# Second layer with samples on the partitions, third layer as a multiply-and-add on VectorE

### Which function is being tuned?

```python
e = jnp.stack([tbl_0[ids[:, 0]], ..., tbl_26[ids[:, 26]]], axis=1)      # 512 x 27 x 128
z = _L0_rec_ref(e, 27)                                                   # 351 products of pairs
h = jnp.concatenate([z, dense_ctx], axis=1)                              # 512 x 367
h = jnp.maximum(h @ W_top1 + b_top1, 0.0)                                # 512 x 512
h = jnp.maximum(h @ W_top2 + b_top2, 0.0)                                # 512 x 256
y = h @ W_top3                                                           # 512 x 1
```

### Which lines change?

The second layer takes `h1` as the stationary operand and `w2` as the moving one, so a chunk's sums are 128 samples by 256 units in one PSUM bank. Its bias, now spread over all partitions by the load, is laid in the bank first: by a ScalarE copy for the first three chunks, by a matmul with a row of ones for the last. The third layer is one VectorE instruction that takes the maximum with zero, multiplies by the weights along the row and adds up. The result has one value on each partition; it is written out in two transfers, three chunks and then one. In the last chunk the second half of chunk 2's second layer stands ahead of `zt`, and the second part of `zt` goes to a bank of `ps_acc`.

```diff
-        steps += [("zt", 0, 0)]
+        steps += [("bias", 0), ("zt", 0, 0)]
...
-                  ("products", 1, 0), ("compact", 1, 0), ("second", 0, 1)]
+                  ("products", 1, 0), ("compact", 1, 0), ("second", 0, 1), ("dot", 0)]
         turns(2)
-        steps += [("zt", 1, 0), ("last", 0), ("first", 1, units[0:2], all_tiles), ("gram", 2, 0), ("first", 1, units[2:3], all_tiles),
+        steps += [("zt", 1, 0), ("bias", 1), ("first", 1, units[0:2], all_tiles), ("gram", 2, 0), ("first", 1, units[2:3], all_tiles),
...
-        steps += [("gram", 2, 2), ("second", 1, 0), ("gram", 2, 3), ("products", 2, 0), ("compact", 2, 0), ("second", 1, 1)]
+        steps += [("gram", 2, 2), ("second", 1, 0), ("gram", 2, 3), ("products", 2, 0), ("compact", 2, 0), ("second", 1, 1), ("dot", 1)]
         turns(1)
-        steps += [("zt", 2, 0), ("last", 1), ("first", 2, units, all_tiles)]
+        steps += [("zt", 2, 0), ("bias", 2), ("first", 2, units, all_tiles)]
...
-        steps += [("products", 3, 0), ("products", 3, 1), ("compact", 3, 0), ("zt", 3, 0), ("second", 2, 1),
-                  ("first", 3, units[:2], all_tiles[:1]), ("compact", 3, 1), ("zt", 3, 1),
+        steps += [("products", 3, 0), ("products", 3, 1), ("compact", 3, 0), ("second", 2, 1), ("bias", 3), ("zt", 3, 0),
+                  ("first", 3, units[:2], all_tiles[:1]), ("compact", 3, 1), ("zt", 3, 1), ("dot", 2),
                   ("first", 3, units[2:], all_tiles[:1]), ("first", 3, units, all_tiles[1:]),
-                  ("second", 3, 0), ("second", 3, 1), ("last", 2), ("last", 3)]
+                  ("second", 3, 0), ("second", 3, 1), ("dot", 3)]
...
-                sp.dma_start(b2[:], b_top2.rearrange("(m p) -> p m", p=P)).then_inc(w_in, 16)
-                sp.dma_start(w3[:], w_top3.rearrange("(m p) o -> p (m o)", p=P)).then_inc(w_in, 16)
-            sp.wait_ge(acc_read, len(numbered))
-            sp.dma_start(y.rearrange("b o -> o b"), y_row[:]).then_inc(y_out, 16)
-            sp.wait_ge(y_out, 16)
+            sp.dma_start(b2[:], b_top2.rearrange("(o n) -> o n", o=1).to_broadcast([P, N2])).then_inc(w_in, 16)
+            sp.dma_start(w3[:], w_top3.rearrange("n o -> o n").to_broadcast([P, N2])).then_inc(w_in, 16)
+            with nc.allow_non_contiguous_dma(reason="results, one value per partition"):
+                for c0, c1 in ((0, CH - 1), (CH - 1, CH)):
+                    sp.wait_ge(dot_done, c1)
+                    sp.dma_start(y[c0 * P:c1 * P, :].rearrange("(c p) o -> p (c o)", p=P), y_sb[:, c0:c1]).then_inc(y_out, 16)
+            sp.wait_ge(y_out, 32)
...
+            def second_bias(r):
+                if r < len(ranges) - 1:
+                    return
+                pe.wait_ge(acc_read, number["first", r - 1, M1 - 1] + 1)
+                pe.matmul(second_sum(r), ones[:], b2[0:1, :], start=True, stop=False, skip_group_check=True)
+
+            def second_layer(r, i):
                 b0, bn = ranges[r]
...
+                if i == 0 and r < len(ranges) - 1:
+                    pe.wait_ge(bias_ready, r + 1)
+                for m in range(M1 // 2 * i, M1 // 2 * (i + 1)):
+                    pe.wait_ge(acc_read, number["first", r, m] + 1)
+                    last = pe.matmul(second_sum(r), h1[:, m, b0:bn], w2[:, m, :], start=False, stop=(m == M1 - 1),
+                                     skip_group_check=True)
+                if i == 1:
+                    last.then_inc(sum_done, 1)
...
+            def dot(r):
+                dve.wait_ge(sum_done, r + 1)
+                dve.scalar_tensor_tensor(h2[:, r, :], second_sum(r), 0.0, w3[:], ALU.max, ALU.mult, accum_out=y_sb[:, r:r + 1]
+                                         ).then_inc(dot_done, 1)
...
+            def second_bias(r):
+                if r == len(ranges) - 1:
+                    return
+                if r == 0:
+                    act.wait_ge(w_in, weight_count)
+                if r > 0:
+                    act.wait_ge(dot_done, r)
+                copy(second_sum(r), b2[:]).then_inc(bias_ready, 1)
```

More of the change, by code:

```diff
@@ L155, in build @@
         w2 = sb("w2", [P, M1, N2])
-        w3 = sb("w3", [P, M2])
+        w3 = sb("w3", [P, N2])
         b1 = sb("b1", [P, M1])
-        b2 = sb("b2", [P, M2])
+        ones = sb("ones", [1, P])
+        b2 = sb("b2", [P, N2])
         h1 = sb("h1", [P, M1, B])
-        h2 = sb("h2", [P, M2, B])
-        y_row = sb("y_row", [1, B])
+        h2 = sb("h2", [P, CH, N2])
+        y_sb = sb("y_sb", [P, CH])
         ps_emb = psum("ps_emb", [P, 2, BANK])
@@ L195, in build @@
         y_out = sem("y_out")
+        bias_ready = sem("bias_ready")
+        sum_done = sem("sum_done")
+        dot_done = sem("dot_done")
         w1_zero = sem("w1_zero")
@@ L297, in build @@
         for what, *which in steps:
-            if what in ("second", "last"):
-                numbered.append((what, *which))
-            elif what == "look" and which[2] == vq[which[0]]:
+            if what == "look" and which[2] == vq[which[0]]:
                 numbered.append(("look", which[0]))
@@ L344, in _ @@
                     sp.dma_start(w2[:, m, :], w_top2[m * P:(m + 1) * P, :]).then_inc(w_in, 16)
-            with nc.allow_non_contiguous_dma(reason="biases and last weights, one value per partition"):
+            with nc.allow_non_contiguous_dma(reason="first biases, one value per partition"):
                 sp.dma_start(b1[:], b_top1.rearrange("(m p) -> p m", p=P)).then_inc(w_in, 16)
-                sp.dma_start(b2[:], b_top2.rearrange("(m p) -> p m", p=P)).then_inc(w_in, 16)
-                sp.dma_start(w3[:], w_top3.rearrange("(m p) o -> p (m o)", p=P)).then_inc(w_in, 16)
-            sp.wait_ge(acc_read, len(numbered))
-            sp.dma_start(y.rearrange("b o -> o b"), y_row[:]).then_inc(y_out, 16)
-            sp.wait_ge(y_out, 16)
+            sp.dma_start(b2[:], b_top2.rearrange("(o n) -> o n", o=1).to_broadcast([P, N2])).then_inc(w_in, 16)
[5 more added lines that the diff above has]
+            sp.wait_ge(y_out, 32)
         @block.gpsimd
@@ L384, in first_sum, with second_sum @@
             return (ps_emb, ps_gram)[m // 2][:, m % 2, 0:n]
+        def second_sum(r):
+            return (ps_bc[:] if r < len(ranges) - 1 else ps_acc[:, 0, :])[:, 0:N2]
         @block.tensor
@@ L494, in turn_products @@
                     pe.wait_ge(zt_ready, KT * c)
+                else:
+                    pe.wait_ge(acc_read, number["first", c - 1, M1 - 1] + 1)
                 for g in parts[c][i].tiles:
                     a, b = tiles[g]
-                    last = pe.transpose((ps_z, ps_bc)[i][0:b - a, g * P:(g + 1) * P], zc[:, c, a:b], ident)
+                    last = pe.transpose((ps_z[:], ps_acc[:, 1, :])[i][0:b - a, g * P:(g + 1) * P], zc[:, c, a:b], ident)
                 last.then_inc(zt_done, 1)
@@ L516, in first_layer @@
                         last.then_inc(acc_done, 1)
-            def second_layer(r, m2):
-                b0, bn = ranges[r]
[L520 to L540, removed]
+            def second_bias(r):
[4 more added lines that the diff above has]
+            def second_layer(r, i):
+                b0, bn = ranges[r]
+                if i == 0 and r < len(ranges) - 1:
[6 more added lines that the diff above has]
+                    last.then_inc(sum_done, 1)
             pe.wait_ge(init_done, 1)
@@ L544, in _ @@
             take = {"ids": broadcast_ids, "ids_turn": turn_ids, "look": look_up, "turn": turn_rows, "gram": gram, "zt": turn_products,
-                    "first": first_layer, "second": second_layer, "last": last_layer}
+                    "first": first_layer, "bias": second_bias, "second": second_layer}
             main = nc.bb_map["main"]
@@ L624, in copy_zt @@
                     a, b = tiles[g]
-                    dve.tensor_copy(zt[0:b - a, g, c * P:(c + 1) * P], (ps_z, ps_bc)[i][0:b - a, g * P:(g + 1) * P]
+                    dve.tensor_copy(zt[0:b - a, g, c * P:(c + 1) * P], (ps_z[:], ps_acc[:, 1, :])[i][0:b - a, g * P:(g + 1) * P]
                                     ).then_inc(zt_ready, 1)
+            def dot(r):
+                dve.wait_ge(sum_done, r + 1)
+                dve.scalar_tensor_tensor(h2[:, r, :], second_sum(r), 0.0, w3[:], ALU.max, ALU.mult, accum_out=y_sb[:, r:r + 1]
+                                         ).then_inc(dot_done, 1)
             dve.memset(warm[:], 0.0).then_inc(init_done, 1)
@@ L630, in _ @@
                 dve.memset(ids_f[:, :, r0 + NF:r0 + Q], 0.0)
+            dve.memset(ones[:], 1.0)
             dve.memset(ps_gram[:], 0.0).then_inc(init_done, 1)
@@ L643, in _ @@
                                   ).then_inc(wide_rows, 1)
-            take = {"parts": low_part, "hot": make_hot, "turn": copy_rows, "products": products, "zt": copy_zt}
+            take = {"parts": low_part, "hot": make_hot, "turn": copy_rows, "products": products, "zt": copy_zt, "dot": dot}
             for what, *which in steps:
@@ L728, in _ @@
```

(2 more changed lines are left out.)

### Where does the old version spend its time?

How to read it: one execution, slowest core, us unless ns; L and a number is a source line. 1 busy time by engine, 2 the same in 40 slices (tenths; PEclk the granted TensorE clock), 3 DMA queues, 4 the chain that set the end, 5 groups by cost and what they waited for, 6 DMA issues and landing times.

```text
span 102.3 us, 3578 instructions
## 1 busy us (share of the span) xinstructions
PE 94.3 (92%) x1520; PEld 78.5 (77%) x1520; DVE 63.9 (63%) x135; ACT 60.1 (59%) x118; POOL 63.9 (63%) x67
## 2 busy tenths in 40 slices
PE   6978999999999999999779999999999969995992
PEld 6825688888688888867578798998688859985980
DVE  4779999999999999987988072204700092207100
ACT  5269878998796997777774128211635233513352
POOL 6577887777777777778777777777777770000000
PEclk9999999999999999999999999999999999999999
DMA  2898869999998899952212221222212221000000
GB/s 52 233 285 189 245 164 226 236 276 250 224 249 223 183 265 246 204 102 61 67 32 63 63 58 43 64 63 55 59 51 59 56 53 32 6 0 6 0 0 1
DMA packets 7605, 12.13 MB, mean 119 GB/s; under 512 B 3840, under 2 KB 4480, under 8 KB 7590
## 3 DMA queue, kind: packets, MB, share of 16 engines
q1 hardware_dynamic: 5462, 7.77, 30.3%
q0 software_dynamic: 1984, 4.07, 16.8%
q10 hardware_dynamic: 144, 0.07, 0.3%
HBM read 11.90 MB, written 0.00 MB: 116 GB/s over the span
## 4 chain that ended last, share of the span: by engine, by line
PE 83%; DVE 9%; DMA 2%; issue 2%; ACT 1%; ACTq 0%
PE ps_acc L428 42%; PE ps_gram L483 12%; PE ps_acc L513 9%; PE ps_emb L464 6%; PE ps_acc L527 6%; DVE z L613 3%; DMA ids_sb<-in_ids 2%; PE ps_acc L538 2%; DVE zc L376 2%; PE ps_z L497 2%; PE ps_emb L513 2%; DVE hot L598 1%; DVE hot L585 1%; PE ps_gram L513 1%; ACT id_row L668 1%
## 5 line engine op out<-in xcount | busy, mean ns | idle before, releaser
L362 POOL DMA_INDIRECT emb<-in_tbl,ids_sb x62 | 62.3, 1005 | 19.9 <-issue 18.3
L428 PE MATMUL ps_acc<-hot,hi 125*128 125x512 f32 (+1 forms) x100 | 39.4, 394 | 1.1 <-DVE hot L598 0.9
L428 PE MATMUL ps_acc<-hot,lo 125*128 125x512 f32 (+1 forms) x100 | 37.9, 381 | 0.0
L598 DVE TENSOR_SCALAR hot<-id_row,cst 125x1024 fp32r<-125x1024 f32 x39 | 27.8, 766 | 0.8 <-ACT id_row L668 0.8
L428 PEld LDWEIGHTS ps_acc<-hot,hi 125*128 125x128 f32 x100 | 18.8, 188 | 5.8 <-issue 1.6
L428 PEld LDWEIGHTS ps_acc<-hot,lo 125*128 125x128 f32 x100 | 18.7, 188 | 3.1 <-DVE lo L570 0.4
L652 ACT ACTIVATE emb_t<-ps_acc 128x512 f32<-128x512 f32 (+1 forms) x12 | 14.2, 1180 | 5.9 <-PE ps_acc L428 5.9
L652 ACT ACTIVATE hi<-table 125x1024 fp32r<-125x1024 f32 (+2 forms) x14 | 13.8, 986 | 5.1 <-DMA table<-in_tbl 5.1
L613 DVE STREAM_TRANSPOSE z<-ps_gram 128x832 f32<-128x832 f32 (+2 forms) x5 | 4.4, 875 | 18.2 <-PE ps_gram L483 18.2
L570 DVE TENSOR_TENSOR lo<-table,hi 125x1024 fp32r<-125x1024 f32 (+2 forms) x14 | 15.3, 1096 | 0.5 <-ACT hi L652 0.4
L483 PE MATMUL ps_gram<-emb_t 128*27 128x27 f32 x1024 | 12.5, 192 | 1.4 <-issue 1.4
(11 more groups left out here) (51 smaller groups left out, 61.5 us busy)
## 6 DMA issues: line engine op xcount, KB each, us to landing
table<-in_tbl SPq DMA_DIRECT2D x8, 448.0 KB
table<-in_tbl SPq DMA_DIRECT2D x2, 560.0 KB
emb<-in_tbl,ids_sb POOLq DMA_INDIRECT x62, 4.3
table<-in_tbl SPq DMA_DIRECT2D x4, 224.0 KB
w<-in_W_top SPq DMA_DIRECT2D x4, 128.0 KB
table<-in_tbl SPq DMA_DIRECT2D x8, 52.0 KB
table<-in_tbl SPq DMA_DIRECT2D x2, 65.0 KB
table<-in_tbl SPq DMA_DIRECT2D x4, 26.0 KB
```

Of the source, the lines that this page charges most:

```text
L362: pool.indirect_dma_start(emb[:, t % ES, s, :], None, tables[f], bass.IndirectOffsetOnAxis(ap=index, axis=0)).then_inc(rows_in[t], 16)
L428: return pe.matmul(ps_acc[:, n % 2, b0:B], part[0:VP, n % PR, q, :], hot[0:VP, slot(n, q), q % IW, b0:B], start=(q == 0 and part is hi), s ...
L598: dve.tensor_scalar(hot[0:VP, slot(n, q0), k0:k1, b0:B], id_row[0:VP, n % IR, k0:k1, b0:B], row, None, ALU.is_equal).then_inc(hot_ready, 1)
```

### How fast was the old version?

| what | value |
|---|---|
| time, median of 3 runs | 103.6 us (102.78 to 103.74) |
| the profiled execution | 104.1 us, of which the span is 102.3 us |
| granted TensorE clock | tenths 9 in all 40 slices (1.0 as a mean, the 2.4 GHz level) |
| busy: TensorE / VectorE / ScalarE | 94.3 us (92%) / 63.9 us (63%) / 60.1 us (59%) |
| the chain that ended last, by engine | PE 83%, DVE 9%, DMA 2%, issue 2%, ACT 1% |
| the same from 60 us on, by line | L513 22.1%, L483 21.5%, L527 13.5%, L613 6.6%, L538 4.9% |

### Did it help?

The kernel now needs 6.6% more time.

| | before | after |
|---|---|---|
| time, median of 10 runs | 103.47 us | 111.8 us |
| ratio after/before, 95% interval | | 1.0658 (1.0583 to 1.0733) |
| span of the profiled execution | 102.3 us | 110.0 us |
| end of the last computing instruction | 100.67 us (100.40 + 0.27) | 100.94 us (100.86 + 0.08) |
| from there to the end of the span | 1.63 us | 9.06 us |

The change makes the kernel about 7% slower.

The account below looks back on a forecast made before the run. The prediction took the last third as a serial chain between TensorE and VectorE, beside which TensorE work is free. Terms +0.7 - 1.3 + 0.3 = -0.3 us gave 103.3 us, set at 103.2 for a shorter instruction stream; range 102.3 to 104.2.

Parts of the forecast that it names:

- the term for the output: Output transfer: one contiguous row becomes 128 separate 4-byte values; issue 0.50 us against 0.27 us, later landing, together +0.3 us.
- The stated way to a slower kernel: Output and middle chunks: scattered writes land over 1 us later, multiply-and-add takes 0.6 us; about 104.8 us.
- The two middle chunks: Chunks 1 and 2: the multiply-and-add delays the zt copy, nothing is gained on TensorE; together +0.7 us.
- the missing gap on VectorE: Chunk 2: VectorE passes from row copy to zt copy without idling, so the multiply-and-add delays zt by its whole length.
- the free filler: Middle chunks, TensorE: the third layer's matmuls only covered the zt copy, so removing them gains nothing.
- the 0.22 us that were read as a wait for `zt`: Middle chunks: the first layer still waited 0.22 us for zt despite the third layer's matmuls.
- The last chunk: Last chunk: moved work fills TensorE's wait, a shorter second layer and one closing VectorE instruction; together -1.3 us.
- The end of it: Last chunk: second layer 1.84 to about 1.75 us; the 1.39 us behind it become about 0.5 us.
- the 0.35 us from the half of the second layer that was moved: Last chunk: half of chunk 2's second layer moves into TensorE's 1.36 us wait for zc, saving about 0.35 us.
- The two terms of the layers: Middle chunks at +0.7 us and last chunk at -1.3 us.

### Why was the prediction wrong?

**The main cause: results written to memory in separate 4-byte pieces land 5 to 8 us late.** The kernel after computes its last value at 100.94 us, 0.27 us later than the kernel before, and then needs 9.06 us to the end of its span where the kernel before needed 1.63 us. With the output alone put back to a contiguous row the kernel took 104.64 us where the kernel before took 105.21 us on that chip; with the scattered output alone put into the kernel before it took 112.06 us, one run, against at most 106.37 us in seven runs without it. It is the size of the pieces, and not their number, the spread over partitions or gaps between them: 128 values of 4 bytes, written alone to neighbouring places from 128 partitions, landed 6.7 us after the issue, 128 pieces of 16 bytes 1.6 us after it, and 512 neighbouring values of 4 bytes from one single partition still took 6.9 us (one run each). In the writes from 128 partitions the packets are not the slow part, since they are through the DMA engines within 1.3 us of the issue; what is slow is the time until the landing is reported. From one partition the packets alone took 3.4 us, so only the last 3.5 us of the 6.9 us are that time. What happens in that time no run shows, and as a piece is as short where it is read as where it is written, the runs do not tell the two ends of the transfer apart. The Trainium skill, page "DMA: Bandwidth & Descriptors", section "Anatomy of one DMA — SWDGE (gpsimd) path", says that a transfer's semaphore fires only when the last byte is confirmed in the target memory; the 7.5 us without a packet fit that, here on the SP queue.

**The failed step is the term for the output.** The prediction took the price of scattering from the issue of a load (0.50 us against 0.27 us), added a guess for the landing and put +0.3 us. It measured +7.43 us. No row of the kernel before showed a scattered write landing, and a load's issue says nothing of it. The stated way to a slower kernel named the right mechanism, writes that land later, and was too small by a factor of seven ("over 1 us", 104.8 us in all).

**The two middle chunks were put at +0.7 us and cost nothing.** The prediction let the new multiply-and-add delay the copy of `zt` by 0.42 us in chunk 2 and 0.28 us in chunk 1, and let nothing be gained where the third layer leaves TensorE. From the start of packing to the first layer's start chunk 1 went from 1.85 us to 1.79 us, chunk 2 from 1.87 us to 1.93 us. Both halves of the step were off. The chain of the kernel before in chunk 2:

```profile
83.70 0.55 PE ps_z L497 x3
84.25 0.53 PE ps_acc L538 x4
84.78 2.93 PE ps_acc L513 x24
```

The copy of `zt` began at 84.28 us, just when TensorE's turn of `zc` had ended (84.25 us), so the missing gap on VectorE did not show that VectorE held it up. And the durations of VectorE's instructions overlap: the multiply-and-add lasts 0.42 us, but the next copy starts 0.34 us behind it, and that copy's successor after 0.60 us, not 0.69 us. Counted from the start of packing, the copy of `zt` starts only 0.03 us later in chunk 1 (1.43 to 1.46 us) and 0.14 us later in chunk 2 (1.45 to 1.59 us). The first layer, for its part, used to start when TensorE had finished the third layer of the chunk before (84.25 + 0.53 = 84.78 us in the chain), so that layer was not the free filler it was taken for; the 0.22 us that were read as a wait for `zt` are the wait of the weight load. Without that layer the first layer starts 0.33 and 0.34 us behind the start of the copy of `zt`, where it was 0.42 us in both chunks. The gain and the delay are about equal.

**The last chunk was put at -1.3 us and gave -0.98 us from the start of packing to the output's issue (8.08 to 7.10 us).** The end of it came as said: the second layer took 1.74 us (1.75 forecast), and from its end to the issue passed 0.49 us instead of 1.39 us. Of the 0.35 us from the half of the second layer that was moved only 0.08 us came: with the bias matmul, 0.62 us in the chain where 0.43 us was forecast, it holds the turn of `zc` back, to 0.81 us after the start of packing instead of 0.56 us, and the first layer starts 1.51 us after that start instead of 1.59 us.

The two terms of the layers were thus off in opposite directions: together -0.6 us was forecast, and -0.99 us came.

**The eleventh table's landing was not in the prediction.** The kernel after reached its first transpose of products 1.26 us later in the profiled execution. The loads that are now spread over all partitions are not shown to do it: with them moved behind all tables the table came no sooner (45.60 us), and with them in place it came at 42.49 us in another run. The two traces with the old layers had it at 44.07 and 44.75 us, five of the six with the changed layers at 45.43 to 46.13 us and the sixth at 42.49 us. What moves it, and whether the change has a part in it, stays open.

So the layers are faster: from the first transpose of products to the last computing instruction the six traces with the changed layers, the kernel after among them, took 40.3 to 40.5 us, the two with the old layers 41.4 us. The output's form took back seven times that.

### What carries over to other kernels?

When a layout puts one result on each partition, price the write by how long the pieces are that it puts into memory, not by its bytes or its issue: ask for the landing of a write of that very shape, and if no trace has one, say that the term is open and widen the range upward. Let each partition write several neighbours (the run with pieces of 16 bytes put the samples in another order, so such a kernel has to lay out its samples to match), or turn the results into a row first. On a serial chain, read the distance between the starts of successive instructions, not the sum of their durations, and look at what released the later one.

### What was unexpected of the hardware?

- Writes of 4 bytes landed 6.7 us (128 alone), 6.9 us (512 from one partition), 8.8 us (512 from 128 partitions), 9.7 us (384) and 8.6 us (128 behind those 384) after their issue; 128 pieces of 16 bytes took 1.6 us, a contiguous row about 1.2 us (0.27 us of issue and 0.9 us of waiting). The step lies between 4 and 16 bytes. The Trainium skill, page "DMA: Bandwidth & Descriptors", section "Specifications", gives 512 bytes as the least transfer for line rate, with a read-modify-write below; pieces of 16 bytes are well below that and show no such delay here, so for the landing of so small an output the measurement decides.
- Landing does not follow the count alone: from 128 to 512 scattered values it went from 6.7 to 8.8 us, but 384 values with nothing in front took 9.7 us. With one run of each, no price per value comes out of this.
- The reports come one by one. In the trace of the 128 values alone the 16 reports of that transfer arrive from 3.2 to 6.7 us after the issue; those of the 128 pieces of 16 bytes arrive from 1.2 to 1.6 us after it.
- TensorE's granted clock fell to the 1.2 GHz level (0.50) at the end of the span of the kernel after: it was still 1.00 from 104 to 105 us and 0.50 from 106 us on, with TensorE idle since 100.5 us. Nothing was left to compute, so it cost nothing; the lower mean clock of that profile (0.981) is a result of the wait, not its cause.
